# Fewer vector passes in the quantisations of a gated feed-forward layer

## The chip, the cores and the metric

The kernel runs on one core of a Trainium2 chip. The metric is the device time of the whole program, in microseconds (us); lower is better. The program holds eight stages (four attention blocks and four feed-forward blocks) that run one after another; the change touches one of them, the second feed-forward layer.

## The reference, cut to what matters

`x` has 8 x 256 tokens of 128 features. Each quantisation takes one scale from the largest magnitude of the whole tensor, rounds, clips and multiplies back:

```python
def act_qdq(x):
    qmax = 2.0 ** (ACT_BITS - 1) - 1.0          # 32767
    scale = jnp.maximum(jnp.max(jnp.abs(x)) / qmax, 1e-12)
    return jnp.clip(jnp.round(x / scale), -qmax - 1.0, qmax) * scale

def fixed_qdq_u16(x):
    scale = 1.0 / 65536.0
    return jnp.clip(jnp.round(x / scale), 0.0, 65535.0) * scale
...
x = act_qdq(x)
up = act_qdq(x @ lpbq_dequant(w_up).T)          # 384 columns
gate = act_qdq(x @ lpbq_dequant(w_gate).T)
sig = fixed_qdq_u16(jax.nn.sigmoid(gate))
gate = act_qdq(gate * sig)
o = act_qdq(gate * up)
return o @ lpbq_dequant(w_down).T
```

So there are five scales, each of which needs the whole tensor before it: of the input, of `up`, of `gate`, of `gate * sig`, and of `gate * up`.

## The kernel before

Features lie on the 128 partitions and the 2048 tokens along the free dimension. `HT` (128 x 2048) is the normalised input, `XT` (128 x 2048) the residual stream, and `U`, `G` and `SG` (128 x 3 x 2048, float32) hold `up`, `gate` and the sigmoid, in three thirds `t` of 128 hidden features each. `l1_ffn` runs a layer norm, prepares the weights, and then calls `l1_ffn_body`, the function that is changed. Between stages stands a barrier of all engines, so nothing of the next stage begins before this one has ended.

Within the stage each engine has its own list of instructions, in the order in which the code is written, and they wait for each other on semaphores. `st.then` issues an instruction and makes VectorE wait until it has finished. The steps are:

- X: the maximum of `HT` on VectorE (L1541), spread over the partitions by GpSimd (L1524), then scale and reciprocal (`scale_of`, L1533 and L1534) and three passes over `HT`: multiply and lower bound (L1538), upper bound and add of `MAGIC`, which rounds (L1539), subtract `MAGIC` and multiply by the scale (L1544).
- The product loop: 12 steps (four chunks of 512 tokens by three thirds). In each TensorE makes a gate block and an up block in PSUM (L1606, L1607), ScalarE copies the gate block to `G` (L1591), VectorE copies the up block to `U` (L1549) and takes the maximum of both copies (L1552, L1554).
- `G` is quantised in three passes over 128 x 6144 (L1538, L1539, L1560), and then ScalarE makes the sigmoid into `SG` (L1594). Meanwhile VectorE quantises `U` in three passes (L1538, L1539, L1563), and then `SG` in three (L1566 to L1568).
- `G` times `SG` (L1569), its maximum (L1570), GpSimd, scale, three passes (L1538, L1539, L1573); times `U` (L1574), maximum (L1575), GpSimd, scale.
- The last quantisation goes third by third (L1538, L1539, L1579), and TensorE multiplies each finished third by the down weights (L1613, 12 matmuls); VectorE adds the result to `XT` (L1583).

Of the kernel before, what the change touches and what calls it, by code (L numbers as in the profile page):

```python
# [7 lines left out]
ALU = mybir.AluOpType  # L8
ACT = mybir.ActivationFunctionType
# [273 lines left out]
MAGIC = 12582912.0  # L283
LOG2E = float(1.0 / np.log(2.0))
# [1219 lines left out]
def l1_ffn_body(nc, C, F):  # L1504

    N3 = 3 * TOK
    def body(xmax, piece_max, spread, x_ready, gu_ready, gu_kept, sig_in, sig_out, o_int, y_ready, added, own):
        with ExitStack() as s:
# [8 lines left out]
            X, UP, GT, G2, OO = range(5)  # L1517
# [9 lines left out]
            def _(dve):  # L1527
                st = Steps(dve, own)

                def scale_of(k):  # L1530

                    dve.wait_ge(spread, k + 1)
                    st.then(nc.vector.tensor_scalar(sc[:, k:k + 1], am[:, k:k + 1], 1.0 / QM, 1e-12, ALU.mult, ALU.max))  # L1533
# [9 lines left out]
                to_int(C.HT[:, :], X)  # L1543
# [23 lines left out]
                st.then(nc.vector.tensor_scalar(flat(SG), flat(SG), 65535.0, MAGIC, ALU.min, ALU.add))  # L1567
                st.then(nc.vector.tensor_scalar(flat(SG), flat(SG), MAGIC, 1.0 / 65536.0, ALU.subtract, ALU.mult))  # L1568
                st.then(nc.vector.tensor_tensor(flat(G), flat(G), flat(SG), ALU.mult))  # L1569
                nc.vector.tensor_reduce(m[:, G2:G2 + 1], flat(G), AX.X, ALU.max, apply_absolute_value=True).then_inc(xmax, 1)  # L1570
                scale_of(G2)
                to_int(flat(G), G2)
                st.then(nc.vector.tensor_scalar(flat(G), flat(G), MAGIC, sc[:, G2:G2 + 1], ALU.subtract, ALU.mult))  # L1573
                st.then(nc.vector.tensor_tensor(flat(G), flat(G), flat(U), ALU.mult))  # L1574
                nc.vector.tensor_reduce(m[:, OO:OO + 1], flat(G), AX.X, ALU.max, apply_absolute_value=True).then_inc(xmax, 1)  # L1575
                scale_of(OO)
                for t in range(3):
                    to_int(G[:, t, :], OO)
                    nc.vector.tensor_scalar(G[:, t, :], G[:, t, :], MAGIC, sc[:, OO:OO + 1], ALU.subtract, ALU.mult).then_inc(o_int, 1)  # L1579
                for c in range(NCH):  # L1580
                    dve.wait_ge(y_ready, c + 1)
                    x = C.XT[:, c * CH:(c + 1) * CH]
                    nc.vector.tensor_tensor(x, x, C.ps[c][:, :], ALU.add).then_inc(added, 1)  # L1583

            @block.scalar
            def _(act):
                for c in range(NCH):
                    for t in range(3):
                        j = c * 3 + t
                        act.wait_ge(gu_ready, j + 1)  # L1590
                        nc.scalar.activation(G[:, t, c * CH:(c + 1) * CH], C.ps[2 * (j % 3)][:, :], ACT.Copy).then_inc(sig_in, 1)  # L1591
                act.wait_ge(x_ready, 2)
                for t in range(3):
                    nc.scalar.activation(SG[:, t, :], G[:, t, :], ACT.Sigmoid).then_inc(sig_out, 1)  # L1594

            @block.tensor
            def _(pe):
# [12 lines left out]
                for t in range(3):  # L1610
                    pe.wait_ge(o_int, t + 1)
# [4 lines left out]
    run_stage(nc, ["xmax", "piece_max", "spread", "x_ready", "gu_ready", "gu_kept", "sig_in", "sig_out", "o_int", "y_ready", "added", "own"], body)  # L1616
# [1159 lines left out]
```

## Time and profile before

| | |
|---|---|
| median of 3 runs | 4229.09 us (4228.21 to 4239.44) |
| the profiled execution | 4227.34 us |
| its span, first to last instruction | 4225.6 us |
| mean granted TensorE clock | 0.893 of full speed |
| busy: TensorE, VectorE, ScalarE, GpSimd | 82%, 65%, 51%, 33% of the span |
| stretch of the changed function in the span | about 606.8 us to 731.5 us |

The span and the execution's own time differ by 1.74 us, which lie outside the first and last instruction. The busy shares are means over eight stages with different limits; the changed function takes some 125 us, 3% of the span.

### The profile page before, as it was taken

How to read it: one execution, taken by the hardware profiler on the slowest of the kernel's cores; microseconds unless marked ns; L12 is line 12 of the kernel's file. 1: busy time of each engine (PE TensorE's matmuls, PEld its weight loads, DVE VectorE, ACT ScalarE, POOL GpSimd, SP SyncE). 2: the span in 40 equal slices, each digit the busy share in tenths (PEclk: the TensorE clock that was granted, in tenths of full speed). 3: DMA queues.
4: the chain of work that ended last, by engine and by line, in shares of the span. 5: the costliest groups of instructions: out<-in, count | busy, mean ns of one | idle time of the engine just before them, and what ended most of it. 6: DMA issues, size and time to landing. Idle time of an engine off the chain costs nothing. (4 is left out here: it accounts for less than half of the span.)

```text
span 4225.6 us, 70085 instructions
## 1 busy us (share of the span) xinstructions
PE 3476.3 (82%) x23384; PEld 2210.3 (52%) x23434; DVE 2756.0 (65%) x8696; ACT 2172.0 (51%) x5082; POOL 1391.5 (33%) x1081
## 2 busy tenths in 40 slices
PE   4824872486999899989989998999899958966888
PEld 3702331133676477657756774677477623433455
DVE  4665658565886688578848884887588645555433
ACT  1022321244887588568847884887488622322321
POOL 0201000002664466356616662665366310000000
PEclk6756986688999999999999999999999978986899
DMA  0004300321000000000000001000100014103100
GB/s 22 1 6 78 36 7 0 61 34 32 4 5 23 9 5 5 23 9 4 4 28 5 5 5 29 4 5 4 28 5 4 4 39 44 17 17 74 28 12 10
DMA packets 132936, 77.77 MB, mean 18 GB/s; under 512 B 56010, under 2 KB 124632, under 8 KB 132572
## 3 DMA queue, kind: packets, MB, share of 16 engines
q1 hardware_dynamic: 132572, 73.21, 8.8%
q8 instruction: 192, 3.15, 0.3%
q14 instruction: 172, 1.41, 0.1%
HBM read 52.35 MB, written 13.64 MB: 16 GB/s over the span
## 5 line engine op out<-in xcount | busy, mean ns | idle before, releaser
L1795 PE MATMUL psum<-Wqkv,xs 128*128 128x512 f32 x1152 | 619.7, 625 | 69.6 <-issue 22.3
L2006 POOL TENSOR_TENSOR t<-qk,TB 128x512 f32<-128x512 f32 x384 | 574.2, 1516 | 142.8 <-ACT sqk L2032 142.8
L1959 DVE CUSTOM_DVE_ANT_0 sml<-psum,win,nrq 128x160 f32<-128x160 f32 (+1 forms) x1536 | 471.5, 363 | 171.8 <-PE psum L1819 169.2
L2084 ACT ACTIVATE el<-sml,nml 128x160 f32<-128x160 f32 (+1 forms) x1536 | 510.0, 408 | 53.6 <-DVE nml L1959 51.9
L2011 POOL TENSOR_TENSOR t<-t,t 128x1024 f32<-128x1024 f32 x192 | 458.2, 2386 | 15.1
L1195 ACT ACTIVATE PT<-psum 128x1024 f32<-128x1024 f32 (+1 forms) x256 | 245.6, 969 | 397.7 <-PE psum L1038 221.1
L2014 POOL TENSOR_TENSOR t<-t,rt 128x512 f32<-128x512 f32 x192 | 201.4, 1049 | 647.7 <-DVE rt L1924 647.3
L1841 PEld LDWEIGHTS psum<-VV,pO 128*128 128x128 f32 x3072 | 379.2, 192 | 62.3 <-issue 37.3
L1841 PE MATMUL psum<-VV,pO 128*128 128x65 f32 x3072 | 389.0, 270 | 11.4 <-ACT pO L2099 6.1
L1001 PE MATMUL psum<-KS,QS 48*128 48x256 bf16 (+2 forms) x1024 | 195.6, 306 | 185.4 <-DMA KS<-qk_parts 90.7
L1819 PE MATMUL psum<-kTl,qTl 64*128 64x160 f32 (+1 forms) x3072 | 293.7, 310 | 0.0
L1819 PEld LDWEIGHTS psum<-kTl,qTl 64*128 64x128 f32 x3072 | 210.6, 186 | 135.6 <-issue 125.6
L2031 ACT ACTIVATE qk<-psum 128x512 f32<-128x512 f32 x384 | 229.0, 596 | 69.2 <-PE psum L1795 68.3
L2099 ACT ACTIVATE pO<-psum 128x512 f32<-128x512 f32 x384 | 229.3, 597 | 58.4 <-PE psum L1827 58.4
L1827 PE MATMUL psum<-ident,el 128*128 128x128 f32 x1536 | 238.3, 278 | 18.7 <-ACT eP L2087 10.5
L1911 DVE TENSOR_TENSOR t<-qk,TA 128x1024 f32<-128x1024 f32 x192 | 252.6, 1315 | 0.0
L1908 DVE TENSOR_REDUCE n<-sqk 128x16 f32<-128x1024 f32 x192 | 233.3, 1215 | 28.9 <-ACT sqk L2032 28.9
L1795 PEld LDWEIGHTS psum<-Wqkv,xs 128*128 128x128 f32 x1152 | 180.3, 195 | 137.2 <-issue 71.1
L1804 PE MATMUL psum<-ident,t 128*128 128x128 f32 x1536 | 249.3, 286 | 2.2 <-ACT sqk L2032 1.9
L1827 PEld LDWEIGHTS psum<-ident,el 128*128 128x128 f32 x1536 | 179.2, 141 | 131.3 <-issue 92.3
L1001 PEld LDWEIGHTS psum<-KS,QS 48*128 48x128 bf16 (+1 forms) x1024 | 55.1, 98 | 340.1 <-issue 184.9
L2032 ACT ACTIVATE sqk<-psum 128x512 f32<-128x512 f32 x384 | 229.7, 598 | 0.0
(511 smaller groups left out, 6590.6 us busy)
## 6 DMA issues: line engine op xcount, KB each, us to landing
qk_parts<-parts SPq DMA_DIRECT2D x24, 512.0 KB, 2.6
QS<-qk_parts SPq DMA_DIRECT2D x384, 32.0 KB
KS<-qk_parts SPq DMA_DIRECT2D x384, 32.0 KB
Wqkv<-in_L_ffn_Wqkv_dram SPq DMA_DIRECT2D x18, 512.0 KB, 4.7
VP<-VV SPq DMA_DIRECT2D x192, 32.5 KB, 1.9
Wo<-in_L_ffn_Wo_dram SPq DMA_DIRECT2D x6, 512.0 KB, 6.3
mi<-in_mask_Bx1xSxS_ik_dram SPq DMA_DIRECT2D x1, 2048.0 KB, 8.5
WV<-in_L_ffn_expert_wv_dram SPq DMA_DIRECT2D x4, 512.0 KB, 5.8
```

The lines of the kernel that those rows point to most:

```text
L1001: mm = nc.tensor.matmul(bankA[x][:, t * S:t * S + keys], QS[r, n % NP, g, t * P:(t + 1) * P], KS[r, n % NP, g, 0:keys], start=True, stop=T ...
L1195: nc.scalar.activation(PT[:, sl % 4, :, 0:SPAN], bankB[sl % 2][:, :, 0:SPAN], ACT.Exp, scale=A.scale).then_inc(p_ready, 1)
L1795: nc.tensor.matmul(F[:, :], xs[:, u // 2 % 2, u % 2 * P:(u % 2 + 1) * P], Wqkv[:, w:w + CH], start=True, stop=True).then_inc(p_full, 1)
L1804: mm = nc.tensor.transpose(F[:, g * P:(g + 1) * P], t1[:, u % 2, qk_kind, h:h + 2, :].rearrange("p h d -> p (h d)"), C.ident[:, :])
L1819: mm = nc.tensor.matmul(SC[c % 2][:, hh, x * W:(x + 1) * W], qT[r, p, 2 * c + x, :], kT[r, p, 2 * c + x, k0:KW], start=(x == 0), stop=True ...
L1827: mm = nc.tensor.transpose(SC[c % 2][:, 0, k * P:(k + 1) * P], e[:, c % 2, k, WIN:KW], C.ident[:, :])
L1841: mm = nc.tensor.matmul(bankO[:, k * (LD + 1):(k + 1) * (LD + 1)], pO[:, c % 2, k, :], VV[:, u % 3, 4 * c + k, :], start=(k == 0), stop=(u ...
L1911: nc.vector.tensor_tensor(t1[:, u % 2, :, H, :], qk[:, :, H, :], TA[:, u % 2, :, :].unsqueeze(2).to_broadcast([P, 2, HH, LD]), ALU.mult).t ...
L1959: last = nc.vector.tensor_tensor_reduce(sm[:, c % 2, k, 0:W], SC[c % 2][:, hh, x * W:(x + 1) * W], win[:, u % 2, 0, KW - W:KW], nrq8[:, u ...
L2006: nc.gpsimd.tensor_tensor(t2[:, :, H, d * H2:(d + 1) * H2], qk[:, :, H, (1 - d) * H2:(2 - d) * H2], TB[:, u % 2, :, d * H2:(d + 1) * H2].u ...
L2011: nc.gpsimd.tensor_tensor(t, t, t2[:, :, H, :], ALU.add).then_inc(t2_ready, 1)
L2084: last = nc.scalar.activation(e[:, c % 2, k, KW - W:KW], sm[:, c % 2, k, 0:W], ACT.Exp, scale=-1.0, bias=nm[:, c % 2, k:k + 1])
```

## The change

It changes how the quantisations of `l1_ffn_body` are written:

- The clips of `act_qdq` are left out, because the scale is the largest magnitude over 32767, so that a rounded value cannot pass the bounds. `rounded` multiplies by the reciprocal and adds `MAGIC` in one pass. The lower bound of the sigmoid's quantisation goes too; its rounding uses `SMAGIC`, which is `MAGIC / 65536`, so that no multiplication by 65536 is needed.
- Where the rounded tensor goes into a product, one `scalar_tensor_tensor` subtracts the magic number and multiplies by the other tensor. `U` and the second `G` stay integers; the product of their scales goes into the last scale, and the last scale is applied where the result is added to `XT`.
- The up blocks are copied out of PSUM by ScalarE. ScalarE also subtracts `MAGIC` from `U`, and from the second half of each third of the last tensor.
- All passes over 128 x 6144 are done in thirds of 128 x 2048, and the sigmoid of a third can start when that third is done.

```diff
-                def to_int(a, k, last=None):
-                    st.then(nc.vector.tensor_scalar(a, a, iv[:, k:k + 1], -QM - 1.0, ALU.mult, ALU.max))
-                    st.then(nc.vector.tensor_scalar(a, a, QM, MAGIC, ALU.min, ALU.add))
+                    else:
+                        st.then(nc.vector.tensor_scalar(sc[:, k:k + 1], am[:, k:k + 1], steps, 1.0 / QM, ALU.mult, ALU.mult))
+                        st.then(nc.vector.tensor_scalar(sc[:, k:k + 1], sc[:, k:k + 1], 1e-12, None, ALU.max))
...
+                    if steps is not None:
+                        st.then(nc.vector.tensor_scalar(iv[:, k:k + 1], iv[:, k:k + 1], steps, None, ALU.mult))
+                def rounded(a, k):
+                    return nc.vector.tensor_scalar(a, a, iv[:, k:k + 1], MAGIC, ALU.mult, ALU.add)
...
-                        nc.vector.tensor_copy(U[:, t, c * CH:(c + 1) * CH], C.ps[2 * (j % 3) + 1][:, :]).then_inc(gu_kept, 1)
...
-                to_int(flat(G), GT)
-                nc.vector.tensor_scalar(flat(G), flat(G), MAGIC, sc[:, GT:GT + 1], ALU.subtract, ALU.mult).then_inc(x_ready, 1)
+                for t in range(3):
+                    st.then(rounded(G[:, t, :], GT))
+                    nc.vector.tensor_scalar(G[:, t, :], G[:, t, :], MAGIC, sc[:, GT:GT + 1], ALU.subtract, ALU.mult).then_inc(x_ready, 1)
                 scale_of(UP)
-                to_int(flat(U), UP)
-                st.then(nc.vector.tensor_scalar(flat(U), flat(U), MAGIC, sc[:, UP:UP + 1], ALU.subtract, ALU.mult))
-                dve.wait_ge(sig_out, 3)
-                st.then(nc.vector.tensor_scalar(flat(SG), flat(SG), 65536.0, 0.0, ALU.mult, ALU.max))
...
+                for t in range(3):
+                    rounded(U[:, t, :], UP).then_inc(u_round, 1)
+                dve.wait_ge(x_ready, 4)
+                for t in range(3):
+                    dve.wait_ge(sig_out, t + 1)
+                    st.then(nc.vector.tensor_scalar(SG[:, t, :], SG[:, t, :], 65535.0 / 65536.0, SMAGIC, ALU.min, ALU.add))
+                    nc.vector.scalar_tensor_tensor(G[:, t, :], SG[:, t, :], SMAGIC, G[:, t, :], ALU.subtract, ALU.mult).then_inc(g_part, 1)
+                    dve.wait_ge(g_part, t + 1)
+                    st.then(nc.vector.tensor_reduce(pieces[:, 0, t:t + 1], G[:, t, :], AX.X, ALU.max, apply_absolute_value=True))
+                nc.vector.tensor_reduce(m[:, G2:G2 + 1], pieces[:, 0, 0:3], AX.X, ALU.max).then_inc(xmax, 1)
                 scale_of(G2)
...
+                    st.then(rounded(G[:, t, :], G2))
+                    dve.wait_ge(u_int, t + 1)
+                    nc.vector.scalar_tensor_tensor(G[:, t, :], G[:, t, :], MAGIC, U[:, t, :], ALU.subtract, ALU.mult).then_inc(g_part, 1)
...
+                st.then(nc.vector.tensor_tensor(sc[:, UG:UG + 1], sc[:, UP:UP + 1], sc[:, G2:G2 + 1], ALU.mult))
+                scale_of(OO, steps=sc[:, UG:UG + 1])
+                for t in range(3):
+                    rounded(G[:, t, :], OO).then_inc(o_round, 1)
+                    dve.wait_ge(o_round, t + 1)
+                    nc.vector.tensor_scalar(G[:, t, 0:TOK - 2 * CH], G[:, t, 0:TOK - 2 * CH], MAGIC, None, ALU.subtract).then_inc(o_int_d, 1)
...
-                    nc.vector.tensor_tensor(x, x, C.ps[c][:, :], ALU.add).then_inc(added, 1)
+                    nc.vector.scalar_tensor_tensor(x, C.ps[c][:, :], sc[:, OO:OO + 1], x, ALU.mult, ALU.add).then_inc(added, 1)
             @block.scalar
...
+                        nc.scalar.activation(U[:, t, c * CH:(c + 1) * CH], C.ps[2 * (j % 3) + 1][:, :], ACT.Copy).then_inc(gu_kept, 1)
...
+                for t in range(3):
+                    act.wait_ge(u_round, t + 1)
+                    nc.scalar.activation(U[:, t, :], U[:, t, :], ACT.Copy, bias=-MAGIC).then_inc(u_int, 1)
+                for t in range(3):
+                    act.wait_ge(o_round, t + 1)
+                    nc.scalar.activation(G[:, t, TOK - 2 * CH:TOK], G[:, t, TOK - 2 * CH:TOK], ACT.Copy, bias=-MAGIC).then_inc(o_int_a, 1)
```

How the instructions stand now is shown at two places. The first is VectorE, from the sigmoid's quantisation to the maximum of its product with the gate (`SG` the sigmoid, `G` the gate, `m_part` and `m_pieces` the maxima of each partition). Before:

```order
L1566 TENSOR_SCALAR SG<-SG 128x6144
L1567 TENSOR_SCALAR SG<-SG 128x6144
L1568 TENSOR_SCALAR SG<-SG 128x6144
L1569 TENSOR_TENSOR G<-G,SG 128x6144
L1570 TENSOR_REDUCE m_part<-G 128x1
```

And the same place of VectorE in the changed kernel, the first of three thirds and the small maximum behind the last:

```order
L1573 TENSOR_SCALAR SG<-SG 128x2048
L1574 SCALAR_TENSOR_TENSOR G<-SG,G 128x2048
L1576 TENSOR_REDUCE m_pieces<-G 128x1
L1573 TENSOR_SCALAR SG<-SG 128x2048
L1574 SCALAR_TENSOR_TENSOR G<-SG,G 128x2048
L1576 TENSOR_REDUCE m_pieces<-G 128x1
L1573 TENSOR_SCALAR SG<-SG 128x2048
L1574 SCALAR_TENSOR_TENSOR G<-SG,G 128x2048
L1576 TENSOR_REDUCE m_pieces<-G 128x1
L1577 TENSOR_REDUCE m_part<-m_pieces 128x1
```

Three full passes over `SG` have become one, and the subtraction has moved into the product. The second place is ScalarE behind its copies of the product loop (`l_w` are weights, `psum` the products). Before:

```order
L1585 UNCONDITIONAL_BRANCH
L1591 ACTIVATE G<-psum 128x512 x12
L1594 ACT_TABLE_LOAD
L1594 ACTIVATE SG<-G 128x2048 x3
L1508 UNCONDITIONAL_BRANCH
```

And ScalarE of the changed kernel, from the last two blocks of the product loop on:

```order
L1603 ACTIVATE G<-psum 128x512
L1604 ACTIVATE U<-psum 128x512
L1607 ACT_TABLE_LOAD
L1607 ACTIVATE SG<-G 128x2048 x3
L1610 ACTIVATE U<-U 128x2048 x3
L1613 ACTIVATE G<-G 128x1024 x3
L1509 UNCONDITIONAL_BRANCH
```

Each product block pair now has two copies on this engine, and six subtractions stand behind the sigmoids; there is still one table load.

## Rows read from the trace of the kernel before

**Rows 1.** Two stretches: length, busy PE, PEld, DVE, ACT, POOL, clock, DMA

```profile
642.00:732.00 90.00, 13.43 (x24) 5.57 (x24) 82.81 (x40) 5.51 (x3) 1.38 (x4) 0.56 0.00 0
...
1400.00:3450.00 2050.00, 1914.17 (x11834) 1308.78 (x11833) 1483.51 (x4922) 1431.53 (x3736) 1048.86 (x670) 0.98 0.04 10
```

**Rows 2.** The waits of 604 to 732 us: total, times, longest

```profile
PE psum L1613 <- DVE G L1579: 77.5, 1, 77.5
```

**Rows 3.** Instructions in time order, end of step X and first matmuls

```profile
start us, us, engine line op out<-in xcount [idle before <-releaser]
...
614.66 1.23 DVE L1539 TENSOR_SCALAR HT<-HT 128x2048 f32<-128x2048 f32 x1
615.92 1.29 DVE L1544 TENSOR_SCALAR HT<-HT,sc 128x2048 f32<-128x2048 f32 x1
...
617.26 2.08 PE L1606 MATMUL psum<-HT,l_w 128*128 128x512 f32 x2 [11.68 <-DVE HT L1544]
...
620.79 0.19 PEld L1606 LDWEIGHTS psum<-HT,l_w 128*128 128x128 f32 x1 [0.47 <-issue]
```

**Rows 4.** The same view, end of the product loop

```profile
636.24 1.02 PE L1606 MATMUL psum<-HT,l_w 128*128 128x512 f32 x2
...
637.95 1.02 PE L1606 MATMUL psum<-HT,l_w 128*128 128x512 f32 x2
...
639.87 0.60 ACT L1591 ACTIVATE G<-psum 128x512 f32<-128x512 f32 x1 [1.12 <-PE psum L1607]
...
641.84 0.68 DVE L1554 TENSOR_REDUCE m_pieces<-U 128x1 f32<-128x512 f32 x1
```

**Rows 5.** The same view, VectorE between the product loop and the last product

```profile
643.91 3.42 DVE L1538 TENSOR_SCALAR G<-G,iv 128x6144 f32<-128x6144 f32 x1
...
654.10 0.15 DVE L1533 TENSOR_SCALAR sc<-m_all 128x1 f32<-128x1 f32 x1
...
654.48 3.42 DVE L1538 TENSOR_SCALAR U<-U,iv 128x6144 f32<-128x6144 f32 x1
...
664.78 3.36 DVE L1566 TENSOR_SCALAR SG<-SG 128x6144 f32<-128x6144 f32 x1
...
681.56 6.55 DVE L1570 TENSOR_REDUCE m_part<-G 128x1 f32<-128x6144 f32 x1
688.59 0.15 DVE L1533 TENSOR_SCALAR sc<-m_all 128x1 f32<-128x1 f32 x1 [0.48 <-POOL m_all L1524]
...
712.91 0.15 DVE L1533 TENSOR_SCALAR sc<-m_all 128x1 f32<-128x1 f32 x1 [0.48 <-POOL m_all L1524]
...
713.29 1.29 DVE L1538 TENSOR_SCALAR G<-G,iv 128x2048 f32<-128x2048 f32 x1
```

**Rows 6.** Groups by line and shape, 604 to 738 us: busy, mean ns

```profile
L1569 DVE TENSOR_TENSOR G<-G,SG 128x6144 f32<-128x6144 f32 x1 | 6.6, 6559 | 0.0
...
L1594 ACT ACTIVATE SG<-G 128x2048 f32<-128x2048 f32 x3 | 5.5, 1899 | 12.4 <-DVE G L1560 12.4
...
...
L1539 DVE TENSOR_SCALAR G<-G 128x2048 f32<-128x2048 f32 x3 | 3.7, 1227 | 0.1
```

**Rows 7.** Groups by line and shape, whole span: forms that occur elsewhere

```profile
L122 DVE SCALAR_TENSOR_TENSOR tt<-psum,y 128x512 f32<-128x512 f32 x8 | 5.1, 681 | 6.8 <-ACT y L156 6.8
...
L2509 DVE SCALAR_TENSOR_TENSOR CV<-HT,cw,CV 128x255 f32<-128x255 f32 x8 | 3.2, 480 | 0.0
```

**Rows 8.** The same view, ScalarE over 1024 columns

```profile
L1195 ACT ACTIVATE PT<-psum 128x1024 f32<-128x1024 f32 x192 | 194.4, 1022 | 313.5 <-PE psum L1038 221.1 <-PE psum L1030 91.5
```

**Rows 9.** Instructions in time order, the first thirds and the last product

```profile
715.88 1.29 DVE L1579 TENSOR_SCALAR G<-G,sc 128x2048 f32<-128x2048 f32 x1
717.08 1.28 DVE L1538 TENSOR_SCALAR G<-G,iv 128x2048 f32<-128x2048 f32 x1
...
717.31 13.43 PE L1613 MATMUL psum<-G,l_w 128*128 128x512 f32 x24 [77.48 <-DVE G L1579]
...
723.28 0.19 PEld L1613 LDWEIGHTS psum<-G,l_w 128*128 128x128 f32 x1 [0.38 <-issue]
```

More of the change, by code:

```diff
@@ L283 @@
 MAGIC = 12582912.0
+SMAGIC = MAGIC / 65536.0
 LOG2E = float(1.0 / np.log(2.0))
@@ L1506, in l1_ffn_body, with body @@
     N3 = 3 * TOK
-    def body(xmax, piece_max, spread, x_ready, gu_ready, gu_kept, sig_in, sig_out, o_int, y_ready, added, own):
+    def body(xmax, piece_max, spread, x_ready, gu_ready, gu_kept, sig_in, sig_out, u_round, u_int, g_part, o_round, o_int_d, o_int_a, y_ready, added, own):
         with ExitStack() as s:
@@ L1516, in body @@
             block = s.enter_context(nc.Block())
-            X, UP, GT, G2, OO = range(5)
+            X, UP, GT, G2, OO, UG = range(6)
             flat = lambda a: a[:, :, :].rearrange("p t n -> p (t n)")
@@ L1528, in _, with scale_of @@
                 st = Steps(dve, own)
-                def scale_of(k):
+                def scale_of(k, steps=None):
                     dve.wait_ge(spread, k + 1)
-                    st.then(nc.vector.tensor_scalar(sc[:, k:k + 1], am[:, k:k + 1], 1.0 / QM, 1e-12, ALU.mult, ALU.max))
+                    if steps is None:
+                        st.then(nc.vector.tensor_scalar(sc[:, k:k + 1], am[:, k:k + 1], 1.0 / QM, 1e-12, ALU.mult, ALU.max))
+                    else:
+                        st.then(nc.vector.tensor_scalar(sc[:, k:k + 1], am[:, k:k + 1], steps, 1.0 / QM, ALU.mult, ALU.mult))
+                        st.then(nc.vector.tensor_scalar(sc[:, k:k + 1], sc[:, k:k + 1], 1e-12, None, ALU.max))
                     st.then(nc.vector.reciprocal(iv[:, k:k + 1], sc[:, k:k + 1]))
-                def to_int(a, k, last=None):
-                    st.then(nc.vector.tensor_scalar(a, a, iv[:, k:k + 1], -QM - 1.0, ALU.mult, ALU.max))
-                    st.then(nc.vector.tensor_scalar(a, a, QM, MAGIC, ALU.min, ALU.add))
+                    if steps is not None:
+                        st.then(nc.vector.tensor_scalar(iv[:, k:k + 1], iv[:, k:k + 1], steps, None, ALU.mult))
+                def rounded(a, k):
+                    return nc.vector.tensor_scalar(a, a, iv[:, k:k + 1], MAGIC, ALU.mult, ALU.add)
                 nc.vector.tensor_reduce(m[:, X:X + 1], C.HT[:, :], AX.X, ALU.max, apply_absolute_value=True).then_inc(xmax, 1)
                 scale_of(X)
-                to_int(C.HT[:, :], X)
+                st.then(rounded(C.HT[:, :], X))
                 nc.vector.tensor_scalar(C.HT[:, :], C.HT[:, :], MAGIC, sc[:, X:X + 1], ALU.subtract, ALU.mult).then_inc(x_ready, 1)
@@ L1565, in _ @@
-                dve.wait_ge(sig_out, 3)
-                st.then(nc.vector.tensor_scalar(flat(SG), flat(SG), 65536.0, 0.0, ALU.mult, ALU.max))
[L1567 to L1570, printed above, removed]
@@ new lines, in _ @@
+                nc.vector.tensor_reduce(m[:, G2:G2 + 1], pieces[:, 0, 0:3], AX.X, ALU.max).then_inc(xmax, 1)
+                scale_of(G2)
+                for t in range(3):
+                    st.then(rounded(G[:, t, :], G2))
+                    dve.wait_ge(u_int, t + 1)
+                    nc.vector.scalar_tensor_tensor(G[:, t, :], G[:, t, :], MAGIC, U[:, t, :], ALU.subtract, ALU.mult).then_inc(g_part, 1)
+                    dve.wait_ge(g_part, 3 + t + 1)
+                    st.then(nc.vector.tensor_reduce(pieces[:, 0, t:t + 1], G[:, t, :], AX.X, ALU.max, apply_absolute_value=True))
@@ new lines, in _ @@
+                nc.vector.tensor_reduce(m[:, OO:OO + 1], pieces[:, 0, 0:3], AX.X, ALU.max).then_inc(xmax, 1)
+                st.then(nc.vector.tensor_tensor(sc[:, UG:UG + 1], sc[:, UP:UP + 1], sc[:, G2:G2 + 1], ALU.mult))
[4 more added lines that the diff above has]
+                    nc.vector.tensor_scalar(G[:, t, 0:TOK - 2 * CH], G[:, t, 0:TOK - 2 * CH], MAGIC, None, ALU.subtract).then_inc(o_int_d, 1)
@@ L1610, in _ @@
                 for t in range(3):
-                    pe.wait_ge(o_int, t + 1)
+                    pe.wait_ge(o_int_d, t + 1)
+                    pe.wait_ge(o_int_a, t + 1)
                     for c in range(NCH):
@@ L1615, in _ @@
                             mm.then_inc(y_ready, 1)
-    run_stage(nc, ["xmax", "piece_max", "spread", "x_ready", "gu_ready", "gu_kept", "sig_in", "sig_out", "o_int", "y_ready", "added", "own"], body)
+    run_stage(nc, ["xmax", "piece_max", "spread", "x_ready", "gu_ready", "gu_kept", "sig_in", "sig_out", "u_round", "u_int", "g_part", "o_round", "o_int_d", "o_int_a", "y_ready", "added", "own"], body)
 def l1_ffn(nc, C):
```

9 lines of the change are left out of this document (1 added, 8 removed).

## The prediction

> **What bounds the kernel now.** I read the busy times by stretch first. Over the whole span TensorE is the busiest engine, but in the 90 us from 642 to 732 us VectorE is busy for 82.81 us, TensorE for 13.43, ScalarE for 5.51 and GpSimd for 1.38 [rows 1]. The reader is to see that this stretch is one engine working alone. The list of waits says the same: TensorE stands still once, for 77.5 us, and what ends that is the last pass of VectorE over the first third [rows 2]. A barrier stands behind the stage, so a microsecond taken from this chain is a microsecond of the program.
>
> Then the instructions in order of time. In step X the three passes over `HT` follow each other, and TensorE starts after the last [rows 3]. In the product loop a gate block's matmul starts 1.71 us after the one before (637.95 - 636.24, with the up block's between them), which is TensorE back to back. VectorE has three operations of 0.68 us per step, each of which starts some 0.09 before the one ahead has ended, as in [rows 9] (1.29 against 717.08 - 715.88); that is 1.77 us, and so it falls behind a little: its last maximum starts at 641.84, 1.97 us after ScalarE began the last gate copy at 639.87 [rows 4]. From 643.91 to the last product's start at 717.31 everything is on VectorE, with two stops of 0.48 us for GpSimd [rows 5, 9].
>
> **The change part by part.** An operation that must wait for the one before starts 0.03 us after its end (615.92 - 614.66 - 1.23) [rows 3]; one that need not wait starts 1.20 us after a 1.29 us pass began [rows 9]. So a pass over 128 x 2048 costs 1.32 us when the next depends on it (1.26 for the form without a per-partition scalar), and 1.20 when it does not [rows 6, 9].
>
> Step X loses its middle pass: 1.26 us [rows 3].
>
> The product loop: VectorE loses its copy and keeps two operations of about 0.6 us, 1.2 per step against TensorE's 1.71. ScalarE gets a second copy, so two of 0.60 us, again 1.2 [rows 4]. Neither holds TensorE; the cover for both is 0.5 us per step, and if an engine needed more than 1.71 the excess would come back twelve times. The end of the loop then follows the last matmul: gate copy at 639.87 - 1.26 = 638.61, up copy 0.60 later, its maximum at 639.85, against 641.84 before. So the start of `G`'s quantisation moves forward by 1.99 us, which holds the 1.26 of step X.
>
> From there to the last product, before and after (differences of starts in [rows 5, 9]):
>
> `G`: 654.10 - 643.91 = 10.19 becomes three times 1.32 + 1.20, 7.56. Saved 2.63.
> `U`: 664.78 - 654.48 = 10.30 becomes three independent passes, 3.60. Saved 6.70. The subtraction on ScalarE is hidden: three sigmoids and three copies of 1.90 us [rows 6] end about 15 us after `G`'s quantisation began, and the product with `U` comes at about 31 us. Without that cover it would cost up to 5.7 us.
> `SG`, product, maximum: 688.59 - 664.78 = 23.81. After: a third costs 1.26 for the pass, 2.31 for the fused product and 2.31 for the maximum (6.55 us over 6144 columns at 1.04 ns each, so 2.28 over 2048, plus 0.03) [rows 5]; three are 17.64, plus a small maximum of 0.15 and the 0.48 of GpSimd, 18.27. Saved 5.54. The sigmoid is done 2 us before VectorE asks for it.
> Second `G`, product with `U`, maximum: 712.91 - 688.98 = 23.93, where 688.98 is 688.59 plus the 0.39 of the scale. After: three times 1.32 + 2.31 + 2.31, 17.82, plus 0.63, 18.45. Saved 5.48.
> The last scale has four small operations where two took 0.38 (713.29 - 712.91): 0.38 more. The product of the scales runs while GpSimd works.
> First third of the last tensor: 717.31 - 713.29 = 4.02. After: 1.32 for the rounding, then the halves side by side, ScalarE's 1024 columns being the longer at 1.02 [rows 8] against about 0.7 on VectorE, and 0.15 for the two hand-overs: 2.49. Saved 1.53. The later thirds are ready long before TensorE asks, since four slow matmuls take more than 6 us [rows 9].
>
> The fused product is the one price that this stage doesn't show. Elsewhere it took 681 ns over 512 columns with a constant, and 480 ns over 255 with a per-partition scalar [rows 7]; from 681 at 512 to the plain product's 6559 at 6144 [rows 6] the slope is 1.04 ns a column, which gives 2.28 over 2048. Bounds: not below a one-tensor pass, 1.23, and not above such a pass and a product one behind the other, 3.5. I take 2.28, since both rows of its own form lie on that line. With six of them the lower end is worth 6.3 us more, the upper costs 7.4.
>
> The four last additions gain a per-partition scalar, some 0.06 us each, of which only the last counts. Sum: 1.99 + 2.63 + 6.70 + 5.54 + 5.48 - 0.38 + 1.53 - 0.06 = 23.4 us. The profiled execution took 4227.34, so 4203.9; the median of the runs shown is 1.75 higher, and from it the time is 4205.7. I say 4205.
>
> A rule of the Trainium skill speaks against two of these moves. The rows show ScalarE at 1.90 us over 2048 columns where VectorE needs 1.23 [rows 6], and ScalarE busy for 5.51 of 90 us [rows 1]. The skill (ScalarE: Activation LUTs, Rules for kernel authors) says to do additions and multiplications on VectorE and not on ScalarE. By that rule the three subtractions of `U` would stand on VectorE, 3.6 us more on the path, and the sum would be 19.8; by the rows the slower engine is free, and the sum stays.
>
> One more price is the clock of TensorE. After a long stop it starts at the lower of its two levels (1.2 of 2.4 GHz): the weight loads grow short 3.5 us after the start of the product loop (620.79 - 617.26) and 6.0 us after that of the last product (723.28 - 717.31) [rows 3, 9]. A slow microsecond costs half of one. So each of the two starts can move by 1.25 us either way, and so can those of later stages, which begin 23 us earlier; I allow 3 us in all.
>
> **The rivals.** First, the fused product takes as long as its two parts one behind the other (3.5 us). For it: no row here has it over two long tiles in SBUF. Against it: both shapes in [rows 7]. The saving is then 16.0, and the time 4213.
>
> Second, that it gives next to nothing, because what counts is how many operations VectorE does and not how long each is. The number of VectorE instructions in the stage is 81 before and 81 after. The rows speak against it: a pass over 6144 columns takes 3.42 us and one over 2048 takes 1.28 [rows 5, 6], so the columns are the cost. The time would be 4229. The skill (VectorE: DVE Perf Modes, Rules for kernel authors) advises to cut the count of chained operations and not to fuse for speed; by that rule this rival would hold.
>
> Third, slower: the granted clock of the long layer loop. TensorE is busy for 1914 of the 2050 us from 1400 to 3450, at a clock of 0.98 [rows 1], and the loop now begins 23 us earlier. If it were granted less, the loss would be 1914 x (0.98 / clock - 1): 36 us at 0.962, from where the kernel is slower by over 0.3%; at 0.95 it is 60 us, and the time 4266. For it: the clock is set by what the engine did before, and the work before it changes its timing. Against it: the loop's own work is untouched and keeps the engine busy for 93% of the time.
>
> Fourth, ScalarE becomes the bound of the product loop. It decides from 1.71 us for two copies; they take 1.2 [rows 4]. At 2.2 us the twelve steps would cost 6 us: 4211.
>
> **How the numbers follow.** Within 0.3% of the time before (12.7 us, about what a measurement can tell from no change) lies what is above 4216.4. Chances: the forecast 0.84; the fused product at its upper end 0.06 and ScalarE as the bound 0.03, both still faster; next to nothing 0.05; slower clock 0.02. Faster 0.93, same 0.05, slower 0.02. The range: the low end is 4205.7 less the 6.3 of a cheap fused product and 2 for the clock, 4197; the high end is the dear fused product, 4213.
>
> **What would show it.** In the profile after: `G`'s first rounding starts near 641.9; the last product near 694; the fused products near 2.28 us; the wait of TensorE for it near 55 us instead of 77.5; ScalarE's two copies within each 1.71 us step; VectorE's busy time down by about 35 us, of which 8 are the copies it gave away, hidden in the loop, and 4 belong to the later thirds of the last tensor, hidden behind the product. I am wrong if the fused product is off its line, if the last small steps take well over 0.2 us each, or if stages after 708 us take longer than they did.

## The result, and the profile after

The changed kernel takes 4211.21 us in the median of 14 runs (4202.12 to 4221.25); the kernel before took 4228.07 in 14 runs beside them (4221.89 to 4239.44). The ratio is 0.996, with an interval of 0.9949 to 0.9971: 16.9 us faster. Two later sets of runs, each on a chip of its own, gave 25.4 and 16.2 us, so the three together are used below. The profiled execution took 4212.32 us, with a span of 4210.5.

The stage first, by windows (length, busy time of PE, PEld, DVE, ACT and POOL, clock, DMA), from the start of step X's maximum to the start of the table load of ScalarE in the layer norm behind the stage. Before:

```profile
606.82:732.12 125.30, 36.00 (x72) 15.25 (x72) 110.22 (x81) 13.96 (x17) 1.76 (x6) 0.63 0.00 0
```

After:

```profile
605.43:707.95 102.52, 35.86 (x72) 15.24 (x72) 77.64 (x81) 28.62 (x35) 1.77 (x6) 0.67 0.00 0
```

The stage is 22.8 us shorter. VectorE's busy time falls by 32.6 us for the same 81 instructions, ScalarE's doubles. The wait of TensorE that was 77.5 us long [rows 2] is now, in the list of waits:

```profile
PE psum L1633 <- ACT G L1613: 55.7, 1, 55.7
```

The instructions in time order, VectorE (to compare with [rows 3, 5]):

```profile
612.12 1.29 DVE L1545 TENSOR_SCALAR HT<-HT,iv 128x2048 f32<-128x2048 f32 x1
613.45 1.28 DVE L1550 TENSOR_SCALAR HT<-HT,sc 128x2048 f32<-128x2048 f32 x1
...
639.31 0.68 DVE L1558 TENSOR_REDUCE m_pieces<-U 128x1 f32<-128x512 f32 x1
...
641.38 1.29 DVE L1545 TENSOR_SCALAR G<-G,iv 128x2048 f32<-128x2048 f32 x1
...
648.94 0.15 DVE L1535 TENSOR_SCALAR sc<-m_all 128x1 f32<-128x1 f32 x1
...
649.32 3.68 DVE L1545 TENSOR_SCALAR U<-U,iv 128x2048 f32<-128x2048 f32 x3
652.92 1.22 DVE L1573 TENSOR_SCALAR SG<-SG 128x2048 f32<-128x2048 f32 x1
654.17 2.29 DVE L1574 SCALAR_TENSOR_TENSOR G<-SG,G 128x2048 f32<-128x2048 f32 x1
656.49 2.29 DVE L1576 TENSOR_REDUCE m_pieces<-G 128x1 f32<-128x2048 f32 x1
...
671.27 0.15 DVE L1535 TENSOR_SCALAR sc<-m_all 128x1 f32<-128x1 f32 x1 [0.48 <-POOL m_all L1525]
...
671.65 1.29 DVE L1545 TENSOR_SCALAR G<-G,iv 128x2048 f32<-128x2048 f32 x1
672.97 2.29 DVE L1582 SCALAR_TENSOR_TENSOR G<-G,U 128x2048 f32<-128x2048 f32 x1
...
690.27 0.21 DVE L1537 TENSOR_SCALAR sc<-m_all,sc 128x1 f32<-128x1 f32 x1 [0.48 <-POOL m_all L1525]
...
691.15 1.29 DVE L1545 TENSOR_SCALAR G<-G,iv 128x2048 f32<-128x2048 f32 x1
```

The fused products take 2.29 us, a plain product's time: the subtraction in them is free. ScalarE's and TensorE's part in the same view:

```profile
638.01 0.60 ACT L1603 ACTIVATE G<-psum 128x512 f32<-128x512 f32 x1 [0.63 <-PE psum L1626]
638.50 0.59 ACT L1604 ACTIVATE U<-psum 128x512 f32<-128x512 f32 x1
...
650.88 5.49 ACT L1610 ACTIVATE U<-U 128x2048 f32<-128x2048 f32 x3
692.47 1.06 ACT L1613 ACTIVATE G<-G 128x1024 f32<-128x1024 f32 x1 [36.10 <-DVE G L1545]
```

```profile
614.79 2.08 PE L1625 MATMUL psum<-HT,l_w 128*128 128x512 f32 x2 [10.59 <-DVE HT L1550]
...
693.68 12.68 PE L1633 MATMUL psum<-G,l_w 128*128 128x512 f32 x24 [55.70 <-ACT G L1613]
```

From the third step on ScalarE stands idle for 0.63 us ahead of each pair of copies: TensorE still sets the pace of the product loop. It also stands idle for 36.10 us behind `U`'s subtractions, which end long before the second `G` asks for them (672.97).

What the stage gained did not all arrive. The part ahead of it is 1.4 us shorter (606.82 against 605.43 us) and the part behind it is 9.1 us longer: 4225.6 - 732.12 = 3493.5 before and 4210.5 - 707.95 = 3502.6 after. Of these 9.1 us, 5.9 lie in the third attention block, which comes behind the next layer norm (199.80 against 205.75 us, see the table below). The experiments ask whether those 9.1 us belong to the change.

### The profile page after: what moved, and what is told of

It reads as the page before. It is cut to its first block and busy times, and to the rows that moved or that the text cites. A ratio compares the mean times of both kernels' runs of the same rounds, so it can differ in the third digit from the quotient of the medians.

```text
span 4210.5 us, 70171 instructions
## 1 busy us (share of the span) xinstructions
PE 3485.2 (83%) x23434; PEld 2207.6 (52%) x23434; DVE 2724.4 (65%) x8696; ACT 2186.7 (52%) x5100; POOL 1391.5 (33%) x1081
```

## The experiments

Each changes one thing against the changed kernel, unless it says otherwise. "Stage" is the window above, "block" the third attention block, from its own table load of ScalarE to the next one.

**The same two kernels again**, in two more sets each, on three chips in all.

```
(no edit: the changed kernel)
```

> The changed kernel once more, to see whether the gap between the stage's own saving and the program's is real. In the two traces the stage takes 125.3 us before (first maximum at 606.8 to the next stage at 732.1) and 102.5 us after, 22.8 less, while the medians differ by 16.9 us. Theory A: the rest of the program drifts from run to run by some us each way, whatever the kernel; then this run's stage again takes 102.5 us, its remaining stages take another time than the 3502.5 us of the first trace, anywhere between 3493 and 3505, and the difference to the kernel before comes out at 23 us within its interval. Theory B: something behind the stage takes about 6 us longer because of the change; then the difference is 17 us again and the remaining stages take about 3502 us again.

> The changed kernel a third time, beside the faster one on the same chip, for a difference between the two and to add to the runs of the changed kernel: the stage takes 102.5 us again; drift alone expects the difference to the kernel before at 22.8 us within its interval, a loss behind the stage expects 17.

The first: 4204.19 us (4201.73 to 4210.31) against 4229.6, ratio 0.9932 (0.9913 to 0.9951). The second: 4216.69 us (4208.46 to 4221.48) against 4232.89, ratio 0.996 (0.9946 to 0.9973). The stage took 102.61 and 102.54 us. A saving of 23 us lies within the first interval (20.7 to 36.8 us) and a saving of 17 does not; the second (11.4 to 22.9) leaves both.

```
(no edit: the kernel before)
```

> The kernel before once more, as a kernel of its own. It shows what a difference of nothing looks like: 0 within its interval. Theory A expects the stages behind the changed one, 3493.5 us in the first trace of this kernel, to come out differently by several us, mostly in the attention stages; theory B expects 3493 to 3495 again.

> The kernel before a third time. A property of the code: the third attention block takes 200 to 203 us again, and the changed kernel pays about 4 us there. A property of the execution: it can as well take 206. The difference to the kernel before is 0 within its interval either way.

Run as a kernel of its own, the one before gave ratios of 0.999 (0.9978 to 1.0003) and 0.9996 (0.9982 to 1.0011), with stages of 125.39 and 125.50 us.

What follows: the stage repeats to 0.2 us in either kernel, a saving of 22.8, 22.8 and 23.0. What lies behind it does not: 3502.6, 3495.5 and 3508.8 us in the changed kernel, 3493.5, 3507.3 and 3497.0 in the one before; the means are 3.0 us apart. So most of those 9.1 us is chance of one execution: another execution of the kernel before is 14 us longer there than the first. Where, the windows over the long layer loop show (columns as above), in the first trace of the kernel before:

```profile
989.28:3479.47 2490.19, 2300.97 (x14244) 1574.91 (x14244) 1799.71 (x5948) 1731.62 (x4499) 1260.29 (x813) 0.97 0.05 12
```

and in the second:

```profile
993.84:3494.50 2500.66, 2312.99 (x14244) 1580.49 (x14244) 1798.44 (x5948) 1731.32 (x4499) 1258.62 (x813) 0.96 0.04 12
```

The same instructions, 12.0 us more TensorE time, a granted clock of 0.96 where it was 0.97, and 10.5 us more in all. For the whole program the mean saving of the three sets is 17.3, 24.7 and 16.4 us, with standard errors of 2.1, 2.1 and 2.5; weighted together 19.7, with 1.3. But the sets differ by more than their own errors; with that scatter counted the error of the 19.7 is about 2.7 (an estimate from these three sets), so neither 17 nor 22.8 is excluded by it.

**The changed kernel with the saved time put back.** Eighteen passes over `HT`, which nothing reads any more, ahead of the last tensor:

```diff
                 scale_of(OO, steps=sc[:, UG:UG + 1])
+                for _ in range(18):
+                    st.then(nc.vector.tensor_scalar(C.HT[:, :], C.HT[:, :], 1.0, 0.0, ALU.mult, ALU.add))
```

> The changed kernel with 18 passes over a 128 x 2048 tile that is no longer needed, put in ahead of the last quantisation, 1.26 us each, 22.7 us in all; the output is unchanged. The stage then takes as long as before the change, 125.2 us, and all that follows begins when it did before. Theory A (drift alone): 22.7 us slower than the changed kernel, equal to the kernel before within 2 us. Theory B1 (what follows is slower because it begins earlier or after a shorter pause of TensorE): only 17 us slower than the changed kernel, and equal to the kernel before. Theory B2 (the changed code itself slows what follows): 22.7 slower than the changed kernel and 6 us slower than the kernel before.

4235.07 us against 4229.6, ratio 1.0008 (0.9993 to 1.0023); as means it is 4.2 us above the kernel before, with a standard error of 2.2. The stage by windows:

```profile
603.82:729.69 125.87, 36.49 (x72) 15.54 (x72) 99.73 (x99) 28.63 (x35) 1.76 (x6) 0.62 0.00 0
```

It is 23.4 us longer than in the changed kernel and 0.6 longer than in the first trace of before. The gain is gone with the stage's time. The whole program lost more than that: 28.9 us in the mean against the changed kernel on the same chip, with a standard error of 2.2, which no stage's length explains. The outcome named beforehand in which only 17 us are lost again is out; the other two, equal to the kernel before or 6 us slower, this set does not separate well, as 4.2 lies between them. The next stages were therefore compared one by one over all traces, and one of them differs. In time order, ScalarE's table loads after the change:

```profile
707.95 1.28 ACT L226 ACT_TABLE_LOAD   x1 [10.56 <-PEq L57]
765.42 1.28 ACT L1179 ACT_TABLE_LOAD   x1 [3.37 <-PEq L57]
971.17 1.28 ACT L226 ACT_TABLE_LOAD   x1 [8.47 <-PEq L57]
```

and in the third run of the kernel before:

```profile
727.36 1.28 ACT L226 ACT_TABLE_LOAD   x1 [72.40 <-PEq L57]
784.71 1.28 ACT L1178 ACT_TABLE_LOAD   x1 [3.47 <-PEq L57]
987.77 1.28 ACT L226 ACT_TABLE_LOAD   x1 [8.17 <-PEq L57]
```

The block takes 205.75 us after and 203.06 before. Here it is for every trace:

| kernel | stage, us | block, us |
|---|---|---|
| before | 125.30, 125.39, 125.50 | 199.80, 203.09, 203.06 |
| changed | 102.52, 102.61, 102.54 | 205.75, 206.11, 205.80 |
| changed, delayed | 125.87 | 205.66 |
| bounds alone | 112.73 | 202.09 |
| products apart | 109.82 | 205.54 |
| VectorE alone | 106.39 | 202.16 |
| whole tensors | 99.31, 99.34 | 202.00, 202.01 |
| more moved | 89.71 | 205.39 |
| more moved, whole maxima | 90.73 | 205.79 |

No edit touches this block. It is 3.9 us longer in the changed kernel than in the mean of before (205.9 against 202.0), and it seems to go with the program: seven traces of five programs lie between 205.4 and 206.1, the other seven traces at 203.1 or below. Within a program it moves too, as the first trace of before with 199.80 shows, but no trace of the one group reaches into the other. The grouping was found by looking through the stages; the last two traces, of whole tensors and of the kernel before, were then taken to test it, and both came out in their group (202.01 and 203.06).

The whole-program times fit it but can't prove it. Against the saving that the stage alone would give, the mean saving is short by 3.1 us in the changed kernel (22.8 and 19.7), 3.7 in the delayed one, 4.8 and 6.2 in the two with more moved (35.7 and 30.9, 34.7 and 28.5), which are the programs with the long block, and by 0.7 on whole tensors (26.1 and 25.4), which has the short one. Each has an error of 2 to 4 us, and on one chip the changed kernel saved 24.7 us, more than its stage.

**Only the bounds left out**, against the kernel before; the fusing, the thirds and ScalarE's share are all undone:

```diff
                 def to_int(a, k, last=None):
-                    st.then(nc.vector.tensor_scalar(a, a, iv[:, k:k + 1], -QM - 1.0, ALU.mult, ALU.max))
-                    st.then(nc.vector.tensor_scalar(a, a, QM, MAGIC, ALU.min, ALU.add))
+                    st.then(nc.vector.tensor_scalar(a, a, iv[:, k:k + 1], MAGIC, ALU.mult, ALU.add))
```

> The kernel before with one part of the change alone: the bounds of the four act_qdq are left out (one rounding pass in place of two), all else as before. If passes cost by their columns (3.39 us over 6144 with the gap behind it, 1.26 over 2048), it saves 1.26 in step X, three times 3.39 for gate, up and second gate, and 1.26 for the first third of the last tensor: 12.7 us of the stage's 125.3, so 112.6. The later thirds are hidden behind the product. If the count of operations were what matters, 7 of 81 go, and the stage loses 7/81 of the 100 us of VectorE's work, 9 us, so 116.

4214.96 us in one run, beside one of 4223.97 before; a single run can't tell such differences, so this edit and the next three are judged by the stage. Stage 112.73 us. In the list of groups (busy, mean ns):

```profile
L1538 DVE TENSOR_SCALAR G<-G,iv 128x6144 f32<-128x6144 f32 x2 | 6.8, 3420 | 0.1
```

A whole-tensor pass keeps its 3.42 us and there is one of them where there were two. This part alone is worth 12.6 of the 22.8 us.

**The six products apart again**, each as a subtraction and a product:

```diff
-                    nc.vector.scalar_tensor_tensor(G[:, t, :], SG[:, t, :], SMAGIC, G[:, t, :], ALU.subtract, ALU.mult).then_inc(g_part, 1)
+                    st.then(nc.vector.tensor_scalar(SG[:, t, :], SG[:, t, :], SMAGIC, None, ALU.subtract))
+                    nc.vector.tensor_tensor(G[:, t, :], G[:, t, :], SG[:, t, :], ALU.mult).then_inc(g_part, 1)
...
-                    nc.vector.scalar_tensor_tensor(G[:, t, :], G[:, t, :], MAGIC, U[:, t, :], ALU.subtract, ALU.mult).then_inc(g_part, 1)
+                    st.then(nc.vector.tensor_scalar(G[:, t, :], G[:, t, :], MAGIC, None, ALU.subtract))
+                    nc.vector.tensor_tensor(G[:, t, :], G[:, t, :], U[:, t, :], ALU.mult).then_inc(g_part, 1)
```

> The changed kernel with the subtraction taken out of the six products again: a pass of 1.23 us over a third and a plain product behind it, in place of one fused operation of 2.29. If the fused form really does the subtraction for nothing, each becomes 1.26 us longer, 7.6 us in all, and the stage takes 110.1 us in place of 102.5. If the plain product were cheaper than the fused one by what the subtraction costs, nothing would change.

4209.34 us in one run. Stage 109.82 us, 7.3 more than the changed kernel. The groups:

```profile
L1575 DVE TENSOR_TENSOR G<-G,SG 128x2048 f32<-128x2048 f32 x3 | 6.9, 2293 | 0.1
...
L1583 DVE TENSOR_SCALAR G<-G 128x2048 f32<-128x2048 f32 x3 | 3.7, 1227 | 0.1
```

A plain product takes 2293 ns, the fused one 2.29 us, and the subtraction that it swallows 1227 ns. The rival of a fused product at 3.5 us is ruled out.

**All on VectorE**: the copies of `U`, its subtractions and the halves of the last tensor taken back from ScalarE.

```diff
                         dve.wait_ge(gu_ready, j + 1)
+                        nc.vector.tensor_copy(U[:, t, c * CH:(c + 1) * CH], C.ps[2 * (j % 3) + 1][:, :]).then_inc(gu_kept, 1)
...
+                for t in range(3):
+                    dve.wait_ge(u_round, t + 1)
+                    nc.vector.tensor_scalar(U[:, t, :], U[:, t, :], MAGIC, None, ALU.subtract).then_inc(u_int, 1)
...
-                    nc.vector.tensor_scalar(G[:, t, 0:TOK - 2 * CH], G[:, t, 0:TOK - 2 * CH], MAGIC, None, ALU.subtract).then_inc(o_int_d, 1)
+                    nc.vector.tensor_scalar(G[:, t, :], G[:, t, :], MAGIC, None, ALU.subtract).then_inc(o_int_d, 1)
```

> The changed kernel with all that moved to ScalarE back on VectorE: the copies of the up blocks, the subtraction of U, and the second halves of the last tensor. By the rows of before: U's subtraction comes back onto the path, three times 1.15 to 1.20, 3.5 us; the product loop is bound by VectorE again at 1.77 us per step and ends 0.7 us later; a last third takes 1.23 on VectorE alone in place of 1.06 on ScalarE, 0.1 more. Together 4.3 us, the stage takes 106.8. The rule that additions belong on VectorE because it is the faster engine would have it no slower than 102.5.

4218.4 us in one run. Stage 106.39 us, 3.9 more than the changed kernel. The group that came back to the path:

```profile
L1572 DVE TENSOR_SCALAR U<-U 128x2048 f32<-128x2048 f32 x3 | 3.5, 1217 | 0.0
```

ScalarE needs 1.83 us where VectorE needs 1.22, and giving it this work, the copies and the halves of the last tensor together still saves 3.9 us of the stage. The Trainium skill (ScalarE: Activation LUTs, Rules for kernel authors) would leave additions and products on VectorE; here, where VectorE alone sets the end and ScalarE is idle, this run decides against it.

**The two middle parts on whole tensors** instead of thirds (`SG`, and the second `G` with its product and maximum):

```diff
-                for t in range(3):
-                    dve.wait_ge(sig_out, t + 1)
...
+                dve.wait_ge(sig_out, 3)
+                st.then(nc.vector.tensor_scalar(flat(SG), flat(SG), 65535.0 / 65536.0, SMAGIC, ALU.min, ALU.add))
+                nc.vector.scalar_tensor_tensor(flat(G), flat(SG), SMAGIC, flat(G), ALU.subtract, ALU.mult).then_inc(g_part, 1)
+                dve.wait_ge(g_part, 1)
+                nc.vector.tensor_reduce(m[:, G2:G2 + 1], flat(G), AX.X, ALU.max, apply_absolute_value=True).then_inc(xmax, 1)
```

> The changed kernel with the sigmoid's pass, both products and both maxima over the whole 128 x 6144 again instead of three thirds; the gate's quantisation stays in thirds. If thirds only pay the fixed part of an operation three times (0.16 us and the 0.03 gap), the two stretches get 0.19 x 2 x 3 = 1.1 us shorter each, and the small maximum of 0.19 goes in both: about 2.7 us less, the stage takes 99.8. If the thirds hide something, as the wait for the sigmoids (VectorE would ask for all three at 652.9, and they were done at 651.0 in the trace of the changed kernel), it gets slower.

> The kernel of the eighth run once more. The runs so far leave one thing behind the stage that goes by kernel: the third attention block (from the table load of the layer norm ahead of it to the one behind, the 12th to 13th table load of ScalarE) took 205.4 to 206.1 us in all seven traces of kernels with the changed products in thirds and the copies on ScalarE, and 199.8, 203.1, 202.1, 202.2 and 202.0 in the two of the kernel before and the fifth, seventh and eighth runs. If that is a property of the program's code or placement, this run gives 202 again, and the kernel is 26.0 us (its stage) faster than the kernel before, within its interval. If it is a property of the single execution, the block comes out anywhere between 200 and 206.

4210.96 us in one run; then, in a set of six, 4206.22 against 4230.8, ratio 0.9937 (0.992 to 0.9955). Stage 99.31 and 99.34 us, 3.2 less than the changed kernel; block 202.00 and 202.01. A group:

```profile
L1573 DVE SCALAR_TENSOR_TENSOR G<-SG,G 128x6144 f32<-128x6144 f32 x1 | 6.6, 6557 | 0.0
```

A third's product holds VectorE for 2.32 us until the next operation starts (654.17 to 656.49 above), three of them for 6.96 us, where one whole operation takes 6.56. The thirds of these two parts buy nothing, since all of it runs on one engine, and cost 3.2 us. With 125.4 - 99.3 = 26.1 of the stage and nothing lost in the block, 26.1 should be seen, and the medians differ by 24.6.

The parts so far, 12.6 for the bounds, 7.3 for the fused products and 3.9 for ScalarE's share, less 3.2 for the thirds, make 20.6 of the 22.8 us. They were taken against different kernels, so the sum is a rough one, and no run takes the rest apart; the pass over `SG` that went beside the one put into the product (a pass of 3.36 us [rows 5]) must be part of it.

**More moved to the idle engine**, a version meant to win: step X and the first third of the last tensor in pieces of 512 columns, so that TensorE starts on the first; and roundings of the second and third thirds of both `G` and all of `U` on ScalarE. The last tensor's subtractions are back on VectorE, and a sigmoid over one column fetches its table early.

```diff
+                for c in range(NCH):
+                    h = C.HT[:, c * CH:(c + 1) * CH]
+                    st.then(rounded(h, X))
+                    nc.vector.tensor_scalar(h, h, MAGIC, sc[:, X:X + 1], ALU.subtract, ALU.mult).then_inc(h_int, 1)
...
+                for t in (1, 2):
+                    nc.scalar.activation(G[:, t, :], G[:, t, :], ACT.Copy, bias=MAGIC, scale=iv[:, GT:GT + 1]).then_inc(g_round, 1)
...
+                for t in range(3):
+                    nc.scalar.activation(U[:, t, :], U[:, t, :], ACT.Copy, bias=MAGIC, scale=iv[:, UP:UP + 1]).then_inc(u_round, 1)
```

> The changed kernel with more taken off VectorE: ScalarE also rounds thirds 1 and 2 of the gate, all of U, and thirds 1 and 2 of the second gate; the input and the first third of the last tensor are quantised in pieces of 512 columns, so that TensorE can start after the first piece. From the durations in the trace of the changed kernel: U's three roundings 3.6 us, two gate roundings 2.2, two of the second gate 2.6, the first pieces 1.7 and 1.6, together 11.7 us less, so the stage takes 91 us. If instead ScalarE becomes the bound between the gate and the sigmoid, the first 2.2 stay where they are, and the stage takes 93 us. The theories on the rest of the program agree here: 11.7 us faster than the changed kernel.

4197.54 us (4193.65 to 4206.79), ratio 0.9916 (0.9897 to 0.9935), the fastest of all. The stage, 12.8 us less than the changed kernel's, by windows:

```profile
606.80:696.51 89.71, 34.35 (x72) 14.63 (x72) 72.50 (x86) 38.80 (x39) 1.76 (x6) 0.69 0.00 0
```

By the starts of the instructions, the roundings that ScalarE took over make the path 8.4 us shorter (2.4 for the gate, 3.3 for `U`, 2.7 for the second `G`). The pieces let TensorE start 1.5 us sooner in step X and 1.4 sooner in the last tensor. The last 1.5 us are TensorE's: behind both starts it was at the lower clock for 3.2 us only, against 5.0 and 4.4. VectorE's busy time falls by just 5.1 us, because the last tensor's subtractions came back to it, beside TensorE's work. VectorE waits for ScalarE once, for 0.35 us:

```profile
646.15 1.23 DVE L1580 TENSOR_SCALAR SG<-SG 128x2048 f32<-128x2048 f32 x1 [0.35 <-ACT SG L1625]
```

**That version with whole maxima:**

```diff
-                    dve.wait_ge(g_part, t + 1)
-                    st.then(nc.vector.tensor_reduce(pieces[:, 0, t:t + 1], G[:, t, :], AX.X, ALU.max, apply_absolute_value=True))
-                nc.vector.tensor_reduce(m[:, G2:G2 + 1], pieces[:, 0, 0:3], AX.X, ALU.max).then_inc(xmax, 1)
+                dve.wait_ge(g_part, 3)
+                nc.vector.tensor_reduce(m[:, G2:G2 + 1], flat(G), AX.X, ALU.max, apply_absolute_value=True).then_inc(xmax, 1)
```

> The kernel of the fourth run with both maxima of the products taken over the whole 128 x 6144 in place of thirds, so that the products of the thirds follow each other without waiting for a maximum. The fixed part of two operations and the small maximum go, 3 x 0.19 us in each of the two stretches: 1.1 us less than the 89.7 us of the fourth run's stage, 88.6. A theory that thirds of the maxima hide waits for ScalarE would have it slower: the second gate's rounding of third 2 is done 3.9 us after its start, and VectorE would ask for it after 1.32 + 2 x 2.3 = 5.9, so no wait is expected.

4205.71 us (4187.36 to 4212.3), ratio 0.9933 (0.9915 to 0.9952), on another chip than the one before it, so the two are compared by stage: 90.73 us against 89.71. A miss by 2.1 us. From the gate's first rounding to that of the last tensor it is 1.6 us shorter, as meant, but both starts of TensorE were at the lower clock for longer (5.3 and 5.9 us, against 3.2 for each there), which made the product loop 1.2 us longer and the end of the stage 1.4. In the stage's whole length a microsecond on VectorE can't be told from that luck in one trace.

## Why the prediction was right

The forecast was 4205, inside 4197 to 4213; 4211.21 was measured. The saving of 16.9 us is past the 12.7 us that the prediction drew as the line to no change, though the interval's edge of 0.9971 just reaches back over it. By the number alone the rival of a dear fused product, at 4213, was the nearer one; it is the stage that decides for the forecast. The stage was to give 23.4 us and gave 22.8. The saving of the medians is 6.5 us short of the sum: 0.6 in the stage, 3.9 in the block behind it if its difference to the mean of before is taken, and 2.0 in what is left, as much as one standard error of that set.

**What bounds it.** One engine alone, with a barrier behind it: the delayed kernel, and the others with another stage length, showed that the program follows it, to within a few microseconds.

**Step X and the product loop, 1.99 us: mis-sized, 1.14.** The instructions fell out as said: the last gate copy to the last maximum of `U` is 1.30 us (638.01 to 639.31) where it was 1.97 [rows 4]. But TensorE's weight loads grew short only 5.0 us after its start (614.79 to 619.78), not 3.5 [rows 3], and from its start to the last gate copy it took 23.22 us in place of 22.61: 0.6 us. Another 0.2 is the maximum of step X on its way over GpSimd (6.31 us from its start to the scale, 6.13 before), a wait that the prediction took as unchanged. The last product had the opposite luck: 4.4 us at the lower clock instead of 6.0 [rows 9], and 0.5 us less from its start to the stage's end. Both lie inside the 1.25 us allowed for each. That the stage's sum is off by 0.6 only is in part this luck: without it 1.2 us would be missing.

**The middle.** Start to start, from the gate's first rounding to the last product, it was 73.40 us (643.91 to 717.31 [rows 5, 9]) and is 52.30 (641.38 to 693.68): 21.10 saved, 21.50 predicted. By terms, predicted length and measured: `G` 7.56 and 7.56; `U` 3.60 and 3.60; `SG`, product, maximum 18.27 and 18.35; the second `G` 18.45 and 18.62; last scale 0.76 and 0.88; the first third 2.49 and 2.53. The few hundredths over are hand-overs between operations: a 2.29 us operation is followed by the next after 2.32 or 2.33, where 2.31 was taken, and that comes twelve times; in the second `G` the small operations behind the last maximum add 0.08. VectorE's busy time fell by 32.6 us where about 35 was said.

**ScalarE is free.** Held: `U`'s subtractions end at 656.4 and are wanted at 672.97. The two copies of the loop take 1.09 of each 1.72 us.

**The rivals.** The fused product is 2.29 us, on its line. The prediction said that both rows of its form lie on that line. Only the first does, as the line was drawn through it: at 255 columns the line gives 414 ns, and the row with a per-partition scalar shows 480 [rows 7]. The six products have a constant, so it did no harm. "Next to nothing, since the count of operations stays" was wrong: the count did stay, 81 and 81, and the stage lost 22.8 us. The rule behind it (the Trainium skill, VectorE: DVE Perf Modes, Rules for kernel authors) has two halves. Not to fuse for speed: fusing saved 7.3 us here. To cut the count: the run on whole tensors agrees, with 3.2 us. The layer loop's clock did not fall: 0.98 from 1400 to 3450 us, TensorE busy for 1914.95 us in place of 1914.17 [rows 1]:

```profile
1400.00:3450.00 2050.00, 1914.95 (x11848) 1310.61 (x11848) 1488.29 (x4938) 1430.60 (x3733) 1048.88 (x670) 0.98 0.04 10
```

**The step that missed** is that the stages behind take what they took, up to 3 us for the clock. That they take longer was one of its own signs of being wrong, and they did, by 9.1 us in the first pair of traces. In that pair 5.9 us are the block's, of which 3.9 repeat against the mean of before; the rest is within what the kernel before does to itself, 14 us in that part. The term that was missing from the sum is this block.

**What stays open.** Why the block takes 205.7 us in some programs. It isn't the moment at which it begins: the delayed kernel begins it at 787.58 us, two traces of before at 784.71 and 789.48, and they take 205.66, 203.06 and 199.80. It isn't the list of semaphores, which the VectorE-alone and whole-tensor kernels share with the changed one. It is lost in the block's first 75 us, where TensorE waits for loads. Its waits there, after:

```profile
PE psum L1002 <- DMA KS<-key_bias: 44.8, 3, 37.1
PE psum L1002 <- DVE mx L1121: 6.2, 13, 2.1
PE psum L1031 <- DMA QS<-NMT: 2.5, 2, 1.4
```

On whole tensors:

```profile
PE psum L1002 <- DMA KS<-key_bias: 42.3, 3, 36.4
PE psum L1002 <- DVE mx L1121: 6.6, 14, 2.1
PE psum L1031 <- DMA QS<-NMT: 1.1, 1, 1.1
```

The two waits for loads of keys and queries are 3.9 us longer together (47.3 against 43.4), in a stage whose loads no edit touches. But this pair overstates it. Over all traces the two waits make 45.5 to 48.6 us in the long group and 42.5 to 46.4 in the short one, and they overlap: the third trace of the changed kernel has 45.5 with a block of 205.80, and VectorE alone has 46.4 with one of 202.16:

```profile
PE psum L1002 <- DMA KS<-key_bias: 43.8, 3, 36.8
PE psum L1031 <- DMA QS<-NMT: 2.6, 2, 1.4
```

What sorts all fourteen traces is TensorE's granted clock over the same 75 us: 0.57 to 0.59 in the seven long blocks, 0.60 to 0.62 in the seven short ones; behind the 75 us it is 0.84 in all. By windows (columns as above), the changed kernel and the third trace of before, whose TensorE is also 29 matmuls further:

```profile
765.42:840.42 75.00, 39.27 (x307) 14.47 (x309) 39.35 (x58) 13.67 (x15) 10.07 (x20) 0.59 0.48 55
...
784.71:859.71 75.00, 42.87 (x336) 16.03 (x340) 40.65 (x61) 15.44 (x17) 10.14 (x21) 0.60 0.47 55
```

Later loads and a lower clock go together there, and no run separates which of them makes the block longer, nor what in the program brings them about.

## What to carry to other kernels

Where one engine works alone between two barriers, add up start-to-start times of its instructions: that gave the stage to 0.6 us in 23, half of which closeness was luck with TensorE's clock. Take out bounds that the scale implies, put a subtraction into the product behind it, give whatever can run beside to an idle engine even if that engine is slower per column, and split only what lets another engine start sooner. Judge such an edit by its stage in the trace; the whole program of 4.2 ms drifts by more than the edit's last microseconds, and one set of paired runs understates that.

## What was not expected of the hardware

An untouched stage changed its length by 3.9 us with the program around it (seven traces of five programs at 205.4 to 206.1 us, four of three other edits at 202.0 to 202.2, three of the kernel before at 199.8 to 203.1). The rest of the program behind the stage ranged over 17 us (3492.3 to 3508.8) in the 14 traces, with a correlation of 0.89 to the time that TensorE spent at its lower clock there (465 to 525 us); this is an observation over traces, and no run set the clock. After a long stop TensorE stayed at the lower clock for 3.2 to 6.0 us with the same matmuls behind it.
